# Six dense experts instead of four in both feed-forward halves, with the final sums on VectorE alone

**Trace summary.** One profiled execution on the slowest core, in us unless ns is written; L12 is line 12 of the kernel. 1 busy time (PEld: TensorE's weight loads), 2 busy tenths in 40 slices (PEclk: granted clock), 3 DMA queues, 4 the chain that ended last, 5 costly groups with the idle time before them and its releaser, 6 DMA issues.

```text
span 1232.3 us, 23971 instructions
## 1 busy us (share of the span) xinstructions
PE 939.7 (76%) x6492; PEld 721.1 (59%) x6493; DVE 658.5 (53%) x2482; ACT 498.8 (40%) x1221; POOL 731.4 (59%) x796
## 2 busy tenths in 40 slices
PE   5779757777778607899999999987795577878760
PEld 4666435655556306777777777765553455656540
DVE  4355692323323247888888888884449332232221
ACT  2223333223222234667677676673233222223220
POOL 1013616888888773666666666663244387888874
PEclk9978978999999857999999999997698798899895
DMA  9950003555555550000000000002400155555557
GB/s 342 290 193 10 1 1 72 90 88 86 90 89 86 79 149 2 1 2 2 2 2 2 2 2 2 2 2 95 188 1 1 44 87 87 86 88 90 87 75 217
DMA packets 59838, 87.27 MB, mean 71 GB/s; under 512 B 9984, under 2 KB 54272, under 8 KB 59136
## 3 DMA queue, kind: packets, MB, share of 16 engines
q0 software_dynamic: 28416, 41.24, 20.4%
q1 hardware_dynamic: 30608, 43.14, 10.4%
q10 hardware_dynamic: 720, 1.65, 0.4%
HBM read 50.73 MB, written 35.27 MB: 70 GB/s over the span
## 4 chain that ended last, share of the span: by engine, by line
PE 23%; DVE 14%; DMA 13%; issue 8%; POOL 3%; ACT 1%; POOLq 1%; DVEq 0%; SPq 0%; ACTq 0%
DMA acc<-yo,sidx 10%; DVE ps L1474 4%; PE ps L1299 4%; PE ps L1269 3%; PE ps L595 3%; PE ps L1284 3%; PE ps L1228 2%; DMA wgu_sb<-wgu 1%; DVE top L1474 1%; POOL xg L995 1%; DVE low1h L880 1%; PE ps L1232 1%; PE ps L1243 1%; PE ps L1237 1%; PE ps L1239 1%
## 5 line engine op out<-in xcount | busy, mean ns | idle before, releaser
L1005 POOL DMA_INDIRECT acc<-yo,sidx x148 | 234.7, 1586 | 51.5 <-issue 37.2
L1474 DVE CUSTOM_DVE_ANT_0 ps<-ps,cst 128x256 f32<-128x256 f32 x512 | 206.2, 451 | 48.4 <-PE ps L1269 46.6
L1569 POOL TENSOR_SCALAR_AFFINE_SELECT expd<-expd 128x512 f32<-128x512 f32 x256 | 157.8, 634 | 105.7 <-ACT expd L1417 101.4
L995 POOL DMA_INDIRECT xg<-table,gidx x148 | 145.7, 984 | 112.1 <-DVE gidx L920 65.7
L1417 ACT ACTIVATE expd<-ps 128x512 f32<-128x512 f32 x256 | 147.9, 603 | 76.0 <-PE ps L1284 74.8
L737 ACT ACTIVATE xgT<-ps 128x256 f32<-128x256 f32 x148 | 56.9, 384 | 252.8 <-PE ps L670 252.8
L933 DVE COPY sidx<-idx 128x1 uint32 (+1 forms) x148 | 22.7, 154 | 249.6 <-DMA acc<-yo,sidx 249.6
L679 PE MATMUL ps<-wgu_sb,xgT 128*128 x592 | 143.6, 369 | 0.8 <-issue 0.5
L670 PE MATMUL ps<-ident,xg 128*128 128x128 f32 x296 | 67.0, 311 | 99.9 <-DMA xg<-table,gidx 93.4
L670 PEld LDWEIGHTS ps<-ident,xg 128*128 128x128 f32 x296 | 36.5, 152 | 139.2 <-DMA xg<-table,gidx 119.9
L679 PEld LDWEIGHTS ps<-wgu_sb,xgT 128*128 128x128 f32 x592 | 102.8, 207 | 21.0 <-issue 19.5
(11 more groups left out here) (219 smaller groups left out, 1994.6 us busy)
## 6 DMA issues: line engine op xcount, KB each, us to landing
wgu_sb<-wgu SPq DMA_DIRECT2D x2, 6144.0 KB, 18.5
acc<-zeros SPq DMA_DIRECT2D x4, 2176.0 KB, 28.6
expd<-acc SPq DMA_DIRECT2D x8, 512.0 KB, 6.7
xnT<-acc SPq DMA_DIRECT2D x16, 256.0 KB, 7.1
wd_sb<-wd SPq DMA_DIRECT2D x1, 3072.0 KB, 33.1
xg<-table,gidx POOLq DMA_INDIRECT x148, 2.9
acc<-yo,sidx POOLq DMA_INDIRECT x148, 3.8
x_res<-x SPq DMA_DIRECT2D x4, 512.0 KB, 10.6
```

The source lines that it names most:

```text
L995: eng.indirect_dma_start(out=xg[:, b.u, :], out_offset=None, in_=table, in_offset=bass.IndirectOffsetOnAxis(ap=gidx[:, b.u:b.u + 1], axis=0))\
L1005: eng.indirect_dma_start(out=F.accs[b.u % NACC], out_offset=bass.IndirectOffsetOnAxis(ap=sidx[:, b.u:b.u + 1], axis=0), in_=yo[:, b.u, :], ...
L1474: eng.tensor_tensor_reduce(out=scores, in0=scores, in1=cc(f"mask{at.slot}"), scale=1.0, scalar=-BIG, op0=ALU.add, op1=ALU.max, accum_out=t ...
L1569: eng.affine_select(out=e, in_=e, compare_op=ALU.is_ge, fill=0.0, base=0, pattern=[[0, 4], [-sign, P]], channel_multiplier=sign).then_inc( ...
```

**Starting point.**

- median of 3 runs: 1233.42 us (1232.45 to 1233.74)
- the profiled execution's own time: 1234.29 us
- its span: 1232.3 us
- busy over the span: PE, PEld, DVE, ACT, POOL: 939.7, 721.1, 658.5, 498.8, 731.4 us
- gathers and scatters of both halves: 148 and 148
- first and last scatter issued: 203.4 and 1204.7 us
- PE busy in 240 to 280, 280 to 320, 320 to 360, 360 to 400 us: 31.28, 30.34, 31.33, 31.25 us
- granted clock in the same four stretches: 0.96, 1.00, 1.00, 0.91
- routing weights cw written by DVE: 115.7 us in the first half, 885.2 us in the second

**Task.**

```python
def ffn(x):                       # x: 2048 x 256, after a layer norm; 32 experts, INTER 96, TOP_K 8
    probs = softmax(x @ gate_weight.T)
    topv, topi = top_k(probs, 8)
    topv = topv / clip(topv.sum(-1, keepdims=True), 1e-12)
    scaled = topv * layer_alpha
    active = scaled >= 0.05       # with a fallback to the likeliest expert if none is active
    w = topv * active
    w = w / clip(w.sum(-1, keepdims=True), 1e-12)
    combine = zeros(T, 32).at[arange(T)[:, None], topi].add(w)
    acc = 0
    for e in range(32):
        g, u = split(x @ w_gu[e].T, 2)
        acc = acc + (silu(g) * u) @ w_d[e].T * combine[:, e:e + 1]
    return acc
```

**Change tried.** Experts 4 and 5 become dense as well, and the sparse blocks hold experts 6 to 31; the routing tables keep their 28 columns, with zeros for the two. Only the gate and up products of the first pair of dense experts are computed ahead (16 units instead of 32). Those of the other two pairs, with their silu, their product on VectorE, their transposes and their down products, go beside the blocks, one tile in front of the loop's blocks, one with the first four blocks, and one with each of the first 14 rounds, so at least 64 blocks remain. At the end of a half VectorE adds each accumulator to the residual, and GpSimd adds nothing.

The diff, cut to its core:

```diff
@@ -31,8 +31,9 @@
 J = T // P
 LOW = 64
 HIGH = T // LOW
-ND = 4
-ES = E - ND
+ND = 6
+FIRST = 4
+ES = E - FIRST
 PARTS = ES * HIGH // P
 BLOCKS = T * TOPK // P + ES + 16
 EBITS = (E - 1).bit_length()
@@ -176,7 +177,8 @@
         RING = 4
         gidx = sb("gidx", [P, RING], U32)
         sidx = sb("sidx", [P, RING], U32)
-        dense_h = sb("dense_h", [P, NT * ND * INTER])
+        cw = sb("cw", [P, NT, E])
+        early_h = sb("early_h", [P, NT, 2 * INTER])
         experts_part = ctx
 
         scratch = ctx = ExitStack()
...
@@ -227,7 +229,9 @@
         sg = sb("sg", [P, 2, INTER])
         hh = sb("hh", [P, 2, INTER])
         hT = sb("hT", [INTER, 2, P])
-        dense_hT = sb("dense_hT", [INTER, ND, P])
+        dense_s = sb("dense_s", [P, 2, INTER])
+        dense_h = sb("dense_h", [P, 2, 2, INTER])
+        dense_hT = sb("dense_hT", [INTER, 3, 2 * P])
         yo = sb("yo", [P, RING, D])
         ctx.close()
         experts_part.close()
@@ -516,17 +520,35 @@
                 return eng.value_load(lists[0:1, b.num:b.num + 1], min_val=0, max_val=E - 1)
             return (b.word >> (EBITS * b.in_word)) & (E - 1)
 
-        PX, PDH, PGU, PDY, PH = 0, 1, (2, 5), 3, 4
-        MIN_STEPS = NT + 1
-        DUNITS = NT * ND // 2
-        BEFORE_RANKS, BEFORE_ROWS = 8 * ND // 2, 13 * ND // 2
-
-        class DenseUnit:
+        PX, PDG, PGU, PDY, PH = 0, 1, (2, 5), 3, 4
+        BESIDE = NT - 2
+        MIN_STEPS = BESIDE + 1
+        EARLY_UNITS, BEFORE_RANKS = NT, 10
+
+        class EarlyUnit:
 
             def __init__(self, k):
-                self.k, self.t, self.pair, self.ring = k, k // (ND // 2), k % (ND // 2), k % 2
-                self.bank = k % 4
-                self.h = dense_h[:, k * 2 * INTER:(k + 1) * 2 * INTER].rearrange("p (e n) -> p e n", e=2)
+                self.k, self.t, self.ring, self.bank = k, k, k % 2, k % 4
+
+        class DenseTile:
+
+            def __init__(self, g):
+                self.g, self.turn, self.t = g, g + 1, NT - 1 if isinstance(g, int) and g < 0 else g
+
+            def pe(self, n):
+                return EARLY_UNITS + 6 * self.turn + n
+
+            def act(self, n):
+                return EARLY_UNITS + 5 * self.turn + n
+
+            def dve(self, n):
+                return 3 * self.turn + n
+
+        def in_front(beside_tiles):
+
+            for c in range(RING):
+                for f in beside_tiles.get(c, ()):
+                    f(DenseTile(-1))
 
         def pipeline(eng, steps, stages, words=False, beside_tiles={}, written_out=False):
 
...
                     if c >= lag:
                         f(Block(0, c - lag))
+                for f in beside_tiles.get(c, ()):
+                    f(DenseTile(0))
             def step(i, beside):
                 word = word_of(i)
                 for c in range(RING):
                     for lag, f in stages:
                         f(Block(i, RING + c - lag, word, RING - 1 + c - lag))
-                    if c in beside:
-                        beside[c](i)
+                    for f in beside.get(c, ()):
+                        f(DenseTile(i + 1))
             if written_out:
...
@@ -588,18 +612,18 @@
                     gate_logits(i - 1)
             gate_logits(NT // U - 1)
 
-            def dense_gate_up(d):
+            def early_gate_up(d):
                 if d.k >= 4:
                     eng.wait_ge(F.dense_act, d.k - 3)
                 for k in range(KC):
-                    ins = eng.matmul(ps[:, d.bank, 0:2 * GU], xnT[:, k, d.t * P:(d.t + 1) * P],
-                                     wgu_sb[:, k, d.pair * 2 * GU:(d.pair + 1) * 2 * GU], start=k == 0, stop=k == KC - 1)
+                    ins = eng.matmul(ps[:, d.bank, 0:2 * GU], xnT[:, k, d.t * P:(d.t + 1) * P], wgu_sb[:, k, 0:2 * GU],
+                                     start=k == 0, stop=k == KC - 1)
                 ins.then_inc(F.dense_pe, 1)
 
             eng.wait_ge(L.xt, NT)
             eng.wait_ge(s_wgu, 16 * (F.n + 1))
             for k in range(BEFORE_RANKS):
-                dense_gate_up(DenseUnit(k))
+                early_gate_up(EarlyUnit(k))
 
...
@@ -612,18 +636,16 @@
             for t in range(NT):
                 ins = eng.matmul(ps[:, 6, 0:ES], ones_bf[:, :], act_bf[:, t, :], start=t == 0, stop=t == NT - 1)
             ins.then_inc(F.made, 1)
-            for k in range(BEFORE_RANKS, BEFORE_ROWS):
-                dense_gate_up(DenseUnit(k))
+            for k in range(BEFORE_RANKS, EARLY_UNITS):
+                early_gate_up(EarlyUnit(k))
 
             eng.wait_ge(F.told, F.ROWS)
             for q in range(2):
                 eng.matmul(ps[:, 7, q * P:(q + 1) * P], ones_r[:, :], v_diag[:, q, :], start=True, stop=True)
                 ins = eng.matmul(ps[0:1, 6, q * P:(q + 1) * P], lists_f[:, q:q + 1], ident[:, :], start=True, stop=True)
             ins.then_inc(F.made, 1)
-            for k in range(BEFORE_ROWS, DUNITS):
-                dense_gate_up(DenseUnit(k))
-
-            eng.wait_ge(F.dense_act, DUNITS)
+
+            eng.wait_ge(F.dense_act, EARLY_UNITS)
             for n, t in placed_tiles():
                 eng.wait_ge(F.low1h, n + 1)
                 eng.wait_ge(F.tok1h, n + 1)
@@ -640,27 +662,50 @@
             eng.wait_ge(F.entries, 1)
             for half in range(2):
                 for q in range(PARTS):
-                    ins = eng.matmul(ps[0:LOW, 4 + half, 0:BLOCKS], entries[:, q, :], pick[:, half, q, :],
+                    ins = eng.matmul(ps[0:LOW, 6 + half, 0:BLOCKS], entries[:, q, :], pick[:, half, q, :],
                                      start=q == 0, stop=q == PARTS - 1)
             ins.then_inc(F.made, 1)
 
             eng.wait_ge(s_wd, 16)
-            eng.wait_ge(F.dense_pool, DUNITS + NT // U)
+            eng.wait_ge(F.dense_pool, EARLY_UNITS + NT // U)
+
+            def dense_gate_up(p):
+                def run(d):
+                    wait_past(eng, F.dense_added, d.dve(-1) if p == 1 else d.dve(1))
+                    for k in range(KC):
+                        ins = eng.matmul(ps[:, PDG, 0:2 * GU], xnT[:, k, d.t * P:(d.t + 1) * P],
+                                         wgu_sb[:, k, p * 2 * GU:(p + 1) * 2 * GU], start=k == 0, stop=k == KC - 1)
+                    ins.then_inc(F.dense_pe, 1)
+                return run
+
+            def dense_turn_h(p):
+                def run(d):
+                    turned = RING * d.g + p - 1
+                    wait_past(eng, F.hT, turned)
+                    if p > 0:
+                        eng.wait_ge(F.dense_added, d.dve(p))
+                    for e in range(2):
+                        h = early_h[:, d.t, e * INTER:(e + 1) * INTER] if p == 0 else dense_h[:, p - 1, e, :]
+                        ins = eng.transpose(ps[0:INTER, PH, (1 + e) * P:(2 + e) * P], h, ident[:, :])
+                    ins.then_inc(F.dense_pe, 1)
+                return run
+
+            def dense_down(p):
+                def run(d):
+                    eng.wait_ge(F.dense_act, d.act((2, 4, 5)[p]))
+                    if p == 0:
+                        wait_past(eng, F.dense_added, d.dve(0))
+                    for e in range(2):
+                        ins = eng.matmul(ps[:, PDY, 0:D], dense_hT[:, p, e * P:(e + 1) * P], wd_sb[:, (2 * p + e) * D:(2 * p + e + 1) * D],
+                                         start=p == 0 and e == 0, stop=p == 2 and e == 1)
+                    if p == 2:
+                        ins.then_inc(F.dense_pe, 1)
+                return run
+
+            beside_tiles = {0: (dense_gate_up(1), dense_turn_h(0)), 1: (dense_down(0), dense_gate_up(2), dense_turn_h(1)),
+                            2: (dense_down(1), dense_turn_h(2)), 3: (dense_down(2),)}
+            in_front(beside_tiles)
             steps = loaded(eng, F)
-
-            def dense_turn_h(i):
-                for e in range(ND):
-                    ins = eng.transpose(ps[0:INTER, PDH, e * P:(e + 1) * P],
-                                        dense_h[:, (i * ND + e) * INTER:(i * ND + e + 1) * INTER], ident[:, :])
-                ins.then_inc(F.dense_pe, 1)
-
-            def dense_down(i):
-                eng.wait_ge(F.dense_act, DUNITS + i + 1)
-                wait_past(eng, F.dense_added, i)
-                for e in range(ND):
-                    ins = eng.matmul(ps[:, PDY, 0:D], dense_hT[:, e, :], wd_sb[:, e * D:(e + 1) * D],
-                                     start=e == 0, stop=e == ND - 1)
-                ins.then_inc(F.dense_pe, 1)
 
             def turn_x(b):
                 eng.wait_ge(F.gath[b.u], b.turn * 16 + 16)
@@ -684,6 +729,9 @@
                 eng.wait_ge(F.h, b.num + 1)
                 if not (isinstance(b.num, int) and b.num < 1):
                     eng.wait_ge(F.hT, b.num)
+                if isinstance(b.num, int):
+                    g, c = (b.num + 2) // RING, (b.num + 2) % RING
+                    eng.wait_ge(F.dense_act, DenseTile(g).act((0, 2, 4, 5)[c]))
```

(113 more changed lines are left out.)

**Estimate beforehand.** GpSimd paces the loop, and TensorE was to become the bound of rounds with dense work. Loops +34 us, the stretch ahead -31 and the ends -7 make -4 us: 1229 us, between 1207 and 1253, with 0.50 for faster.

**After the run.** Run time went down by 6.9%.

The changed kernel takes 1147.53 us (median of 4 runs, 1145.25 to 1149.76) against 1232.93 us before: a ratio of 0.9311, 95% interval 0.9286 to 0.9335, faster by 6.9%. The profiled execution took 1149.76 us with a span of 1147.7 us.

A forecast was written before the change was run, and what follows sets the result against it.

The forecast's parts named there:

- dense work in the loop: Loop over blocks: TensorE becomes the bound of the 15 rounds that carry dense work, +30 us a half.
- fewer blocks: Loop: two experts fewer are 4 to 6 blocks fewer, mostly one round of four, sometimes two, say -17 us a half.
- the stretch ahead of the loop: Ahead of the loop: VectorE's rank wait falls, its list wait goes, ScalarE's queue shortens; -15.5 us a half, -31 in both.
- the fill: Start of the loop: the tile in front and the fuller start add about 4 us a half.
- the final sums: End of each half: GpSimd's last sum and queue go, one VectorE addition comes; -7 us in both halves.
- The failed step: Loop: TensorE's round grows from about 9.9 to 14 us, 14.7 with waits, above GpSimd's 12.7 us.
- the added work: Per loop round on TensorE: two gate-up units 2.8 us, two transposes 0.3 us, two down products 1.0 us.

**Why the time fell by 85 us, where 4 were forecast.**

The forecast was 1229 us, between 1207 and 1253, as a small difference of large terms: dense work in the loop would cost 30 us a half, fewer blocks would give 17 a half and the stretch ahead of the loop 15.5, the fill would cost 4, and the final sums would give 7 in both. The measured time is 1147.5 us. The direction was right, but the forecast gave it a chance of only 0.50, and one step failed outright; the terms for the blocks, for the stretch ahead of the loop and for the fill were too small.

**The failed step: that TensorE would become the bound of the loop.** It was argued that TensorE, busy for 9.9 us of GpSimd's 12.75 us round, would with the added work need 14 to 14.7 us. It needs 11.9: with two more gate and up units in each round, which made TensorE the bound, a round took 14.50 us, of which the added units are 2.58. 11.9 is just under GpSimd's 12.75, so the round stayed where it was. With the two experts kept in the blocks, and so as many blocks as before, the stretch from first to last scatter took 232.4 and 219.6 us against 231.6 and 220.4 before: 60 us of forecast cost were zero. More than half of the error is the base: at the spacing of a full TensorE the added work of a round is 3.66 us (two units of 1.29, two transposes of 0.11, two products of 0.43), which leaves an estimated 8.3 us for the work before, where 9.9 were taken. Behind a wait the records cover more time than the same matmuls take when they follow one another: in the timeline two transposes of the gathered block stand 0.40 us ahead of the next product after a wait, 0.22 without one, and the product 0.75 against 0.65 us. The first four lines are the timeline of the kernel before, after a wait; the last four that of the kernel with two more units a round, without one:

```profile
291.10 0.44 PE L670 MATMUL ps<-ident,xg 128*128 128x128 f32 x2 [1.36 <-DVE hh L927]
291.50 0.91 PE L679 MATMUL ps<-wgu_sb,xgT 128*128 x4
292.25 0.27 PE L687 MATMUL ps<-ident,hh 128*96 128x128 f32 x1
292.36 0.60 PE L694 MATMUL ps<-wd_sb,hT 96*128 x2
```

```profile
241.75 0.38 PE L715 MATMUL ps<-ident,xg 128*128 128x128 f32 x2
241.97 0.82 PE L724 MATMUL ps<-wgu_sb,xgT 128*128 x4
242.62 0.27 PE L735 MATMUL ps<-ident,hh 128*96 128x128 f32 x1
242.73 0.67 PE L742 MATMUL ps<-wd_sb,hT 96*128 x2
```

So busy time of a TensorE that waits is not what its work costs once it is full. The added work was also priced too high, at 4.1 us and 0.7 of waits: a gate and up unit at 1.42 us from a stretch that began at a low granted clock, where it is 1.29 at a clock of 1.00, and the transposes at 0.17 each, where two take 0.22 us. The forecast also took GpSimd to be idle for 15.5 of 160 us. Those are its gaps ahead of the scatters; ahead of the gathers stand 15.5 us more. It changed nothing, as no gap in 210 to 350 us was longer than 0.3 us.

The Trainium skill, in "Perfetto Trace Analysis", section "Identifying the Most-Contended Engine", says that the busy share of matmuls is not a good measure of how full TensorE is, and names that of the weight loads as one of two better ones. The traces agree in part: in 140 us of the loop the weight loads were busy for 79.4 us before, 104.7 after, and 106.8 with two more units a round, when TensorE was the bound; the busy share of the matmuls was 77%, 98% and 99.8%. Before the change the weight loads were at 74% of what the full TensorE shows (79.4 of 106.8), the matmuls at 77%; by the estimate above its work was 8.3 of 12.75 us, 65%. After it they stood at 98% for both, so here neither tells 0.8 us of room from none.

**The blocks gave more than forecast.** It was reckoned that experts 4 and 5 fill 4 to 6 blocks of 128 tokens, mostly one round of four, sometimes two. Two rounds went in each half: 76 and 72 blocks became 68 and 64, and with the two experts left in the blocks they were 76 and 72 again and the time 51.0 us longer. This is the largest single part, 16 blocks at GpSimd's 3.19 us. The forecast's 4 to 6 are about what the mean of all sparse experts gives, 2.6 blocks each; how many tokens each expert gets was in none of the rows. As blocks come in whole rounds, these counts don't say how many of the 8 blocks the two experts filled. The 64 of the second half are also the least that the changed kernel runs, and whether fewer would do is not shown.

**The stretch ahead of the loop gave 43 us, not 31.** The part of TensorE's queue was as forecast in kind: VectorE's waits for ranks and lists fell from 16.2 and 5.0 us to 8.8 and 0.9 in the second half, and from 7.1 and 5.0 to 0.0 and 1.6 in the first. Putting the ten units that stood ahead of the ranks and the lists back on TensorE alone, without the six behind them, cost 22.5 us in both halves. What was missed is GpSimd. Its four multiplies of the dense activations by the weights, 12.35 us, ran while VectorE built its one-hot tables, and each held one operation of VectorE to 3.1 or 3.6 us instead of 0.5 or 1.1. With the multiplies cut to almost nothing in the kernel before, it took 1212.2 instead of 1231.9 us, 19.7 us less. After the change they are half as long and run earlier, beside smaller operations: the 14 operations that build the pick table take 6.4 us instead of 2.9 in the second half and 3.9 in the first. VectorE's wait of 3.4 us for ScalarE in each half went as well; ScalarE was busy with the last early units up to 925.5 us, and those units are gone. This was read from the traces: no run puts the last six units back. The Trainium skill states the mechanism in "SBUF — State Buffer", section "Who interferes with whom": VectorE and GpSimd share a pair of ports, taken as a lock for a whole instruction, and a VectorE instruction with two inputs in SBUF collides with a GpSimd instruction that reads SBUF. The traces agree: the held operations have two such inputs, there is one of them for each of the four multiplies, and each lasts about as long as one of these (3.09 us). The pick operations, which read one table and a column of constants, were stretched too, so two such inputs are not the only case here. The runs show that GpSimd's multiplies hold VectorE, not the port itself.

**The fill cost 15 us, not 8.** From first gather to first scatter it is 26.8 and 25.0 us, where it was 17.0 and 19.7. The dense tile in front of the blocks is a chain over TensorE, ScalarE and VectorE, and the first blocks wait behind it. It starts at a low clock, the lower of the two levels: the granted clock is 0.50 in 159 to 164 us and in 900 to 908 us, behind stretches in which TensorE was busy for 59% and 65% (120 to 158 and 854 to 898 us), and it is 1.00 in 912 to 924 us. In the second half the first two dense units take 2.86 and 2.22 us in the chain, where they take 1.29 in the loop. In the first half ScalarE clears a buffer of the attention, 128 x 4096. Before, that lay ahead of the first gathered block (183.53 to 187.15 us; the block's first copy came at 190.16). Now it comes behind the dense tile and holds that copy, and TensorE waits for it (start us, us, engine, line):

```profile
169.46 3.62 ACT L793 ACTIVATE seen_q<-zeros 128x4096 fp32r<-128x4096 f32 x1 [0.39 <-issue]
172.98 0.36 ACT L800 ACTIVATE xgT<-ps 128x256 f32<-128x256 f32 x1
```

No run takes the tile or the clear away, so their shares are read from the traces only.

**The final sums came close**, 7 us forecast: GpSimd's sums put back cost 5.6 us on the same chip, 1152.3 against 1146.7 us.

The main cause: the change takes 16 of 148 blocks (51 us) out of a loop that GpSimd paces, and pays for them with TensorE time that fitted into the room beside it; half of the early TensorE work and GpSimd's long multiply leave VectorE's path in addition (43 us). The fill of the loops took 15 us of it back.

**What to carry to other kernels.**

Where an engine waits between instructions, don't add its busy time to new work to see whether it becomes the bound: take the spacing of starts from a stretch where it runs without a wait, at the same granted clock. Before work is moved, count what fills the loop that is to shrink, here the blocks of the very experts, and look for operations of VectorE whose length stands out from their neighbours: GpSimd's timeline over the same stretch tells who holds them. Moving work into a loop bound by another engine is free up to a point that can be near: here 0.8 us of a 12.75 us round were left, and two more units of 1.29 us each made a round 1.75 us longer.

**What the runs showed of the hardware that was not expected.**

Transposes of float32 blocks of 128 x 128 followed each other at 0.11 us when TensorE did not wait (two in 0.22), so a transpose in a full stretch costs a fourth of the 0.43 us of a product over 256 columns, not the half that its columns suggest. The product leaves two records in the trace, the transpose one. TensorE held a granted clock of 1.00 through all of 210 to 350 us with 98% and 99.8% busy, while before the change, busy for 77%, it had 0.98, and 0.96 when GpSimd's multiply was cut. A GpSimd multiply over 128 x 1536 float32 made operations of VectorE of 0.5 and 1.1 us last 3.1 and 3.6 us; four of them cost the kernel 10 us in each half.
